# First convolution: residue tiles on two 64-row halves, issued in twos

## The diff under test

Each residue gets 16 rows in place of 10, so that the 8 residues of a group fill 128 rows. Residues are laid so that even ones lie on rows 0 to 63 and odd ones on rows 64 to 127; a residue tile reads only the 64 rows of its half, for weights and input. Four weight sets serve where eight did, with a mask of their own. Two residue tiles that follow each other always lie on different halves, and the table issues all 16 in eight twos: the single one of place 7 goes to place 10. The unused rows' weights are zeroed; one constant more is loaded.

```diff
--- before.py
+++ after.py
@@ -20,7 +20,8 @@
 Q = SAMPLES // (STRIDE0 * RES0)
 SPAN = STRIDE0 * RES0
 HALF = RES0 // 2
-XR = HALF * TAPS0
+PITCH = 16
+XR = HALF * PITCH
 PAIRS = B // 2
 N = 2 * Q
 BLK = Q // 2
@@ -60,8 +61,8 @@
 
 
 
-EXTRA = {0: "< z c", 1: "pc", 2: "", 3: "a0", 4: "pb a1", 5: "a2 l l", 6: "a3", 7: "l", 8: "", 9: "l l",
-         10: "l a4", 11: "a5", 12: "", 13: "< l l c a6 l l", 14: "< l l c", 15: "", 16: "l l a7",
+EXTRA = {0: "< z c", 1: "pc", 2: "", 3: "a0", 4: "pb a1", 5: "a2 l l", 6: "a3", 7: "", 8: "", 9: "l l",
+         10: "l l a4", 11: "a5", 12: "", 13: "< l l c a6 l l", 14: "< l l c", 15: "", 16: "l l a7",
          17: "< l l a8 c"}
 ATT = 9
 
@@ -69,6 +70,12 @@
 def residue(k):
 
     return (k + 2) % RES0
+
+
+def place(r):
+
+
+    return r // HALF, r % 2 * (HALF // 2) + r % HALF // 2
 
 
 def order(slots, first, last, with_next, with_att):
@@ -115,7 +122,7 @@
 
 
 def audio_tower(nc, xt, w0, wc, aff, projw, projb, wqkv, bq, bkv, wproj, bproj, wr, br, w1, b1, w2, b2,
-                ident, center, ones, onesc, gmask, rmask, amask, valid, bmask, tri, iota, ids, select, partm,
+                ident, center, ones, onesc, gmask, rmask, mmask, amask, valid, bmask, tri, iota, ids, select, partm,
                 xs_dram, yc_dram, yu_dram, out):
     with ExitStack() as ctx:
         def sb(name, shape, dt=F32):
@@ -145,6 +152,7 @@
         partm_sb = sb("partm_sb", [P, 2])
         gmask_sb = sb("gmask_sb", [XR, XR])
         rmask_sb = sb("rmask_sb", [XR, HALF])
+        mmask_sb = sb("mmask_sb", [XR, HALF // 2])
         ones_pp = sb("ones_pp", [P, P])
         amask_sb = sb("amask_sb", [P, C2])
         valid_sb = sb("valid_sb", [P, 1])
@@ -162,8 +170,8 @@
 
         QP = Q + 1
         sizes = [RES0 * 2 * QP, 8 * 2 * QP, 4 * 2 * QP, 2 * 2 * QP, 2 * Q, 2 * T5, 2 * T6]
-        views = {"wcv": (P, NTAP, C), "center_sb": (P, P), "w0c": (P, HALF, TAPS0), "w0t": (XR, P),
-                 "w0r": (XR, HALF, P), "projw_sb": (P, C2), "projb_sb": (P, C2), "wqkv_sb": (P, 2, 3 * C2),
+        views = {"wcv": (P, NTAP, C), "center_sb": (P, P), "w0c": (P, HALF, PITCH), "w0t": (XR, P),
+                 "w0r": (XR, HALF // 2, P), "projw_sb": (P, C2), "projb_sb": (P, C2), "wqkv_sb": (P, 2, 3 * C2),
                  "bkv_sb": (P, 2 * C2), "wproj_sb": (P, 2, C2), "bproj_sb": (P, C2), "xnorm": (XR, 2, N),
                  "vv": (P, 2, BLK), "y0": (P, 2, BLK), "na": (P, BLK), "nb": (P, BLK), "c2": (P, 2, BLK), "d2": (P, 2, BLK),
                  "rstd": (P, BLK), "rest": (P, BLK), "select_f": (P, 4, P), "prx": (P, 4 * 2 * XR),
@@ -324,14 +332,14 @@
         STEPS = 8
         EARLY = 12
         NEWTON = 9
-        N_WLOADS = 31
+        N_WLOADS = 32
 
         yu = w1_all[:, 0:PAIRS * C2].rearrange("p (j n) -> p j n", j=PAIRS)
 
         @block.sync
         def _(sp):
             for dst, src in [(id_sb[:], ident), (ones_sb[:], onesc), (gmask_sb[:], gmask), (rmask_sb[:], rmask),
-                             (ones_pp[:], ones), (center_sb[:], center), (amask_sb[:], amask),
+                             (mmask_sb[:], mmask), (ones_pp[:], ones), (center_sb[:], center), (amask_sb[:], amask),
                              (valid_sb[:], valid), (bmask_sb[:], bmask),
                              (tri_sb[:], tri), (iota_sb[:], iota), (ids_sb[:], ids),
                              (select_f, select), (partm_sb[:], partm), (wcv[:, 0:TAP0[7], :], wc), (wcv[:, TAP0[7], :], ident),
@@ -353,10 +361,11 @@
                 for r in range(RES0):
                     lo = STRIDE0 * r
                     k = min(TAPS0, SPAN - lo)
-                    p0 = (r % HALF) * TAPS0
-                    sp.dma_start(xin[p0:p0 + k, r // HALF, :], cols[lo:lo + k, :]).then_inc(load_x, 16)
-                over = xt[0:TAPS0 - STRIDE0, bass.ds(i * N, N)].rearrange("p (b q) -> p b q", b=2)
-                sp.dma_start(xin[XR - (TAPS0 - STRIDE0):XR, 1, :].rearrange("p (b q) -> p b q", b=2)[:, :, 0:Q - 1],
+                    h, j = place(r)
+                    p0 = j * PITCH
+                    sp.dma_start(xin[p0:p0 + k, h, :], cols[lo:lo + k, :]).then_inc(load_x, 16)
+                over = xt[0:TAPS0 - k, bass.ds(i * N, N)].rearrange("p (b q) -> p b q", b=2)
+                sp.dma_start(xin[p0 + k:p0 + TAPS0, h, :].rearrange("p (b q) -> p b q", b=2)[:, :, 0:Q - 1],
                              over[:, :, 1:Q]).then_inc(load_x, 16)
 
             sp.wait_ge(xin_inited, 1)
@@ -576,18 +585,19 @@
                 nc.vector.memset(spare(), 0.0).then_inc(ycopy_done, 1)
             nc.vector.memset(spare(), 0.0).then_inc(steps_v, 1)
             nc.vector.tensor_copy(select_sb[:], select_f)
+            link(nc.vector.memset(w0c[:], 0.0))
             link(nc.vector.tensor_reduce(wmean[:], wcv[:], AX_X, ALU.add))
             link(nc.vector.tensor_scalar(wmean[:], wmean[:], 1.0 / C, None, ALU.mult))
             nc.vector.tensor_tensor(wcv[:], wcv[:], wmean[:].unsqueeze(2).to_broadcast([P, NTAP, C]),
                                     ALU.subtract).then_inc(w_center, 1)
             dve.wait_ge(w0_ps, 1)
-            link(nc.vector.tensor_copy(w0c[:], ps_a[:, 0:TAPS0].unsqueeze(1).to_broadcast([P, HALF, TAPS0])))
+            link(nc.vector.tensor_copy(w0c[:, :, 0:TAPS0], ps_a[:, 0:TAPS0].unsqueeze(1).to_broadcast([P, HALF, TAPS0])))
             nc.vector.memset(spare(), 0.0).then_inc(w0_done, 1)
             dve.wait_ge(w0_ps, 2)
             link(nc.vector.tensor_tensor(gram[:], ps_a[0:XR, 0:XR], gmask_sb[:], ALU.mult))
             link(nc.vector.tensor_copy(w0t[:], ps_a[0:XR, P:2 * P]))
-            for r in range(HALF):
-                last = nc.vector.tensor_scalar(w0r[:, r, :], w0t[:], rmask_sb[:, r:r + 1], None, ALU.mult)
+            for m in range(HALF // 2):
+                last = nc.vector.tensor_scalar(w0r[:, m, :], w0t[:], mmask_sb[:, m:m + 1], None, ALU.mult)
             last.then_inc(w0_done, 1)
             LINK0 = links[0]
             ATT_LINKS = 7
@@ -611,8 +621,8 @@
                 then(nc.vector.scalar_tensor_tensor(d, a, 1.875, y, ALU.add, ALU.mult))
                 then(nc.vector.scalar_tensor_tensor(a, d, -0.5, d, ALU.mult, ALU.mult))
                 then(nc.vector.tensor_tensor(c, a, v, ALU.mult))
-                wide = [BLK, 4 * 2 * HALF, TAPS0]
-                nc.vector.scalar_tensor_tensor(prx[0:BLK].rearrange("p (m k) -> p m k", k=TAPS0),
+                wide = [BLK, 4 * 2 * HALF, PITCH]
+                nc.vector.scalar_tensor_tensor(prx[0:BLK].rearrange("p (m k) -> p m k", k=PITCH),
                                                c.unsqueeze(2).to_broadcast(wide), 1.5,
                                                d.unsqueeze(2).to_broadcast(wide), ALU.add, ALU.mult).then_inc(prstd_ready, 1)
 
@@ -1054,7 +1064,9 @@
                     pe.wait_ge(xn_ready, i + 1)
                 else:
                     pe.wait_ge(l0_gelu, i * RES0 + k - 1)
-                mm(ps_l0[:, k % 2, 0:N], w0r[:, r % HALF, :], xnorm[:, r // HALF, :], start=True, stop=True).then_inc(l0_ready, 1)
+                h, j = place(r)
+                rows = slice(XR // 2 * (j // 4), XR // 2 * (j // 4 + 1))
+                mm(ps_l0[:, k % 2, 0:N], w0r[rows, j % 4, :], xnorm[rows, h, :], start=True, stop=True).then_inc(l0_ready, 1)
 
             def need(i, slots, s, first):
 
@@ -1288,7 +1300,7 @@
     f = np.float32
     p = np.arange(P)
     ident = np.eye(P, dtype=f)
-    rows = np.arange(XR) // TAPS0
+    rows, taps = np.arange(XR) // PITCH, np.arange(XR) % PITCH
     amask = np.zeros((P, C2), f)
     amask[:, 0:P] = (p[:, None] // HEAD == p[None, :] // HEAD) * HEAD ** -0.5
     amask[0:CB, P:] = amask[0:CB, 0:CB]
@@ -1301,6 +1313,7 @@
         "onesc": np.full((P, QUAD), 1.0 / P, f),
         "gmask": ((rows[:, None] == rows[None, :]) / P).astype(f),
         "rmask": (rows[:, None] == np.arange(HALF)[None, :]).astype(f),
+        "mmask": ((rows[:, None] % 4 == np.arange(4)[None, :]) & (taps[:, None] < TAPS0)).astype(f),
         "amask": amask,
         "valid": (p % PAD6 < T6).astype(f)[:, None].copy(),
         "bmask": ((p[:, None] // PAD6 == np.arange(2)[None, :]) & (p[:, None] % PAD6 < T6)).astype(f),
```

## The computation

```python
CONVS = [(128, 10, 5)] + [(128, 3, 2)] * 4 + [(128, 2, 2)] * 2
h = x[:, None, :]                                  # x: (64, 20000) f32
for w, g, b, s in zip(conv_ws, ln_gs, ln_bs, strides):
    h = _conv1d(h, w, s)                           # 'VALID'
    h = jnp.swapaxes(h, -2, -1)
    h = _fp32_layernorm(h, g, b)                   # over the 128 channels
    h = jnp.swapaxes(h, -2, -1)
    h = jax.nn.gelu(h, approximate=False)
norm_h = _fp32_layernorm(jnp.swapaxes(h, 1, 2), fln_g, fln_b)
h = norm_h @ proj_w + proj_b                       # then attention and the expert layer
```

## Where the time went without the edit

| | before |
|---|---|
| time, median of 3 (lowest to highest) | 3249.74 us (3242.91 to 3254.03) |
| span of the profiled execution | 3366.4 us |
| mean granted TensorE clock, whole span | 0.944 |
| busy, share of span: PE / PEld / DVE / ACT / POOL | 88% / 49% / 73% / 43% / 5% |
| 100 to 2680 us: PE busy / DVE busy / ACT busy of 2580 us | 2526.83 / 2193.41 / 1322.98 us |
| 100 to 2680 us: granted TensorE clock | 1.00 |

### One profiled run, no edit

How to read it: one execution, slowest core, us unless ns; L and a number is a source line. 1 busy time by engine, 2 the same in 40 slices (tenths; PEclk the granted TensorE clock), 3 DMA queues, 4 the chain that set the end, 5 groups by cost and what they waited for, 6 DMA issues and landing times.

```text
span 3366.4 us, 61852 instructions
## 1 busy us (share of the span) xinstructions
PE 2978.1 (88%) x16246; PEld 1662.8 (49%) x16247; DVE 2464.6 (73%) x9970; ACT 1457.3 (43%) x2622; POOL 175.9 (5%) x210
## 2 busy tenths in 40 slices
PE   6999999999999999999999999999999742958850
PEld 2444554444444455454444444454454322957850
DVE  1888888888888888888888888888888743622331
ACT  1455455555555555555555555554555310212210
POOL 1000000000000000000000000000000003032020
PEclk9999999999999999999999999999999855978885
DMA  4000000000000000000000000000000013112121
GB/s 125 5 5 4 4 4 4 6 6 6 4 4 4 4 4 4 4 4 4 4 4 4 4 4 4 4 4 4 4 4 1 1 47 108 36 56 60 41 51 46
DMA packets 59365, 59.25 MB, mean 18 GB/s; under 512 B 12265, under 2 KB 54985, under 8 KB 59025
## 3 DMA queue, kind: packets, MB, share of 16 engines
q1 hardware_dynamic: 53008, 44.78, 5.1%
q0 software_dynamic: 6144, 12.59, 1.4%
HBM read 35.80 MB, written 21.53 MB: 17 GB/s over the span
## 4 chain that ended last, share of the span: by engine, by line
issue 75%; PE 14%; DVE 5%; another core or an unknown queue 2%; DVEq 1%; POOL 1%; SPq 0%; ACT 0%; POOLq 0%; DMA 0%
PE ps_r L1239 3%; PE ps_y L1101 2%; PE ps_l L1229 1%; PE ps_l L1230 1%; PE ps_l L1057 1%; PE ps_y L1229 1%; PE ps_y L1230 1%; POOL trs L439 1%; SPq L346 0%; DVEq L1006 0%; DVE pool L690 0%; PE ps_r L1121 0%; DVEq L998 0%; PE ps_v L1112 0%
## 5 line engine op out<-in xcount | busy, mean ns | idle before, releaser
L1101 PE MATMUL ps_y<-pool 128*128 128x500 f32 (+2 forms) x3228 | 1503.4, 580 | 11.6 <-ACT pool L512 6.9
L512 ACT ACTIVATE pool<-pool,aff_sb 128x500 f32<-128x500 f32 (+2 forms) x549 | 425.4, 775 | 1102.1 <-DVE pool L690 1102.1
L1101 PEld LDWEIGHTS ps_y<-pool 128*128 128x128 f32 x3228 | 553.5, 191 | 533.9 <-issue 488.8
L690 DVE TENSOR_TENSOR pool<-pool,ps_r 128x500 f32<-128x500 f32 (+2 forms) x582 | 356.3, 612 | 267.8 <-PE ps_r L1121 180.2
L1057 PE MATMUL ps_l<-pool 80*128 80x500 f32 x1024 | 504.7, 612 | 1.3 <-DVE pool L630 1.3
L501 ACT ACTIVATE pool<-ps_l,aff_sb 128x500 f32<-128x500 f32 x512 | 379.4, 768 | 87.6 <-PE ps_l L1057 81.2
L1121 PEld LDWEIGHTS ps_r<-parts,select_sb 128*128 128x128 bf16 x2328 | 162.3, 97 | 358.2 <-DVE parts L742 186.6
L521 ACT ACTIVATE pool<-ps_y 128x500 f32<-128x500 f32 (+2 forms) x582 | 304.7, 523 | 41.0 <-PE ps_y L1101 35.2
L523 ACT ACTIVATE pool<-ps_y 128x500 f32<-128x500 f32 (+2 forms) x582 | 308.8, 531 | 0.0
L1057 PEld LDWEIGHTS ps_l<-pool 80*128 80x128 f32 x1024 | 185.5, 193 | 191.8 <-issue 171.2
L1121 PE MATMUL ps_r<-parts,select_sb 128*128 128x125 bf16 (+2 forms) x2328 | 212.7, 213 | 64.0 <-DVE parts L742 63.9
(11 more groups left out here) (218 smaller groups left out, 3379.5 us busy)
## 6 DMA issues: line engine op xcount, KB each, us to landing
pool<-in_xt SPq DMA_DIRECT2D x480, 19.5 KB
xs_dram<-zrow SPq DMA_DIRECT2D x31, 192.0 KB, 2.9
pool<-xs_dram SPq DMA_DIRECT2D x62, 96.0 KB
pool<-in_w SPq DMA_DIRECT2D x8, 576.0 KB
yc_dram<-pool SPq DMA_DIRECT2D x34, 96.0 KB
pool<-in_w SPq DMA_DIRECT2D x8, 384.0 KB
out_dram<-h SPq DMA_DIRECT2D x8, 372.0 KB
yu_dram<-pool SPq DMA_DIRECT2D x28, 96.0 KB
```

Of the source, the lines that this page charges most:

```text
L512: nc.scalar.activation(dst, src, ACT.Identity if layer == 7 else ACT.Gelu, bias=aff_sb[:, 1, layer:layer + 1], scale=aff_sb[:, 0, layer:la ...
L690: nc.vector.tensor_tensor(nrm[:, k % 2, 0:n], ycp[:, k % LAG, 0:n], ps_r[:, k % 2, 0:n], ALU.mult).then_inc(norm_done, 1)
L1101: last = mm(ps_y[:, s % 2, 0:n].rearrange("p (b q) -> p b q", b=2), wcv[:, TAP0[layer] + k, :], rows[k], start=(k == 0), stop=(k == len(ro ...
```

## Measured

Change in run time: +0.39%.

| | before | after |
|---|---|---|
| time, median of 15 runs (lowest to highest) | 3250.84 us (3239.16 to 3254.03) | 3261.53 us (3254.64 to 3270.53) |
| ratio after to before, 95% interval | | 1.0039 (1.0028 to 1.0049) |
| 300 to 2400 us: PE busy / DVE busy of 2100 us | 2065.64 / 1785.51 us | 1976.76 / 1777.73 us |
| mean round of the pair loop (30 rounds) | 81.43 us | 81.83 us |

The kernel became slower by 0.39%, some 11 us. The mean round is the time between VectorE's first multiply for the second pair and for the last one, over 30: (2521.2 - 78.44) / 30 before and (2530.1 - 75.06) / 30 after. The spans of the two profiled executions (3366.4 and 3258.6 us) don't show the change: up to the last of those multiplies they differ by 9 us, and what follows, which the change leaves alone, took 845 us in one and 728 us in the other.

A forecast was written before the change was run, and what follows sets the result against it. TensorE was taken to set the pace, busy 2526.83 of 2580 us in the pair loop. A gain of 3.8 less 0.5 us a round, by 31 rounds 102 us, plus perhaps 2, gave 3145 us, range 3085 to 3210.

The forecast's parts named there:

- two f32 residue tiles on separate 64-row halves, issued one behind the other (a two), stream together: TensorE, pair loop: tiles on separate halves with own PSUM banks overlap, costing about 0.9 us in place of 1.68.
- TensorE sheds some 6 us a round: Pair loop: with residue tiles streaming two at once, TensorE's work falls by some 6 us in each round.
- Not all that TensorE sheds reaches the end: Pair loop: VectorE goes nearly in step with TensorE, so somewhat over half counts, 3.8 us a round.
- The longer spread of the inverse root: VectorE's Newton result, spread to 1024 elements in place of 640: 0.83 us becomes about 1.3, costing 0.5 us a round.
- The sum, 3.3 us net a round: Pair loop: 3.8 us gained against 0.5 us for the spread; by 31 rounds, 102 us.
- another 2 us for the first pair's tiles: First pair's residue tiles: may give another 2 us beyond the 31 rounds.
- all 8.4 us as waiting at the multiply: VectorE, pair loop: it waits only 8.4 us of a round, all taken to be at its multiply.
- The strongest way to the other side: f32 halves do not overlap, TensorE sheds nothing, only the longer spread is left: 3265 us; slower has chance 0.07.

## Looking back

### Why the prediction was wrong

The main cause: the change removed three VectorE instructions ahead of the pair loop, and with the loop's code three instructions earlier each jump back from the end of the loop's body to its start waits for one more 8 KB load of code. VectorE's wait at the loop head grew from 2.93 to 5.58 us, TensorE stood 2.99 us a round behind it, and at 2.76 us a round (81.83 with the code moved, 79.07 with it put back) that took back all of the 2.36 us that the change had won. With three small memsets, which do no work for the result, put back ahead of the loop the same kernel took 3174.0 us in place of 3261.53, 2.4% faster than the kernel before; and the kernel before, with its loop code moved by the same three instructions, took 3367.91 us in place of 3253.96.

Point by point:

- That two f32 residue tiles on separate 64-row halves, issued one behind the other (a two), stream together: right. A two takes 1.04 us, not 1.68 or 1.78. It was put at 0.9, from instructions of 0.42 us; those of the 64-row tiles take 0.52 us, one alone (1524.78 to 1525.31 us, the first of a two whose second tile came later) as well as two at once.
- TensorE sheds some 6 us a round (eight twos): too much. Before, the seven twos and the two single tiles of a round held it for 13.94 us. After, five twos at 1.04, one at 1.14 and two at 1.63 and 1.69 us make 9.66, so 4.28 us are shed. The two slow ones follow soon on another two, and the second tile must wait until ScalarE has read the bank of the tile two before it. In the changed kernel with three memsets put back, ScalarE's GELUs of one two and the start of the next two on TensorE show this:

```profile
1554.66 1.43 ACT L510 ACTIVATE pool<-ps_l,aff_sb 128x500 f32<-128x500 f32 x2 [0.35 <-PE ps_l L1071]
```

```profile
1555.54 1.70 PE L1071 MATMUL ps_l<-pool 64*128 64x500 f32 x4
1557.17 2.17 PE L1115 MATMUL ps_y<-pool 128*128 128x124 f32 x6
```

  The GELUs end at 1556.09 us, 0.55 us after the next two began, and the second tile of that two starts at 1556.14 us. In the changed kernel itself the weight load for the second tile of such a two, at 1525.38 us, is shown waiting 0.30 us for that GELU.
- Not all that TensorE sheds reaches the end, since VectorE goes nearly in step: right, and 3.8 of the 6 us a round were counted. Measured, with the loop's code at its old place in both: 82.02 us a round with the residue tiles over all 128 rows, 79.07 on the halves, so 2.95 of the 4.28 us.
- The longer spread of the inverse root costs 0.5 us a round: about right. The instruction went from 0.826 to 1.224 us, and all of the change but the halves and the moved code cost 0.59 us a round (82.02 less the 81.43 of the kernel before); the spread's part of that was not measured alone.
- The sum, 3.3 us net a round, another 2 us for the first pair's tiles, and 3145 us: without the moved code it would have been 2.36 us a round (81.43 less 79.07) and 3174.0 us, inside the range of 3085 to 3210 us that was given. The 2 us can't be read: the multiply from which the rounds are counted started between 67.06 and 78.70 us in the five traces, and earliest where nothing streamed together.
- The step that failed is a term that the sum put at nothing without a reason, the jump back: it held only instructions that run in the loop, and took the loop's code to cost the same wherever it lies. In its place the runs show 2.65 us a round more wait at VectorE's loop head (2.93 to 5.58). The row with VectorE's waits before read "issue 2.9" beside the waits for TensorE, and the prediction counted all 8.4 us as waiting at the multiply that a faster TensorE could use. 2.9 of them were the jump back, which no work on TensorE shortens, and which three instructions fewer ahead of the loop nearly doubled.
- The strongest way to the other side was said to be halves that don't overlap, at 3265 us. The measured 3261.53 us came near that by accident: the halves did overlap, and the loss came from the jump back.

That the wait is for code is shown by its moving with three VectorE instructions, in both directions and in both kernels, and by one load more inside it: between 300 and 2400 us each of the 79 jumps back in the three kernels with the loop's code at its old place waited 2.91 to 3.21 us with one load inside, and each of the 51 in the two kernels with it three instructions earlier 5.03 to 5.58 us with two. VectorE started again 1.2 to 1.7 us after the last of these loads had ended, in all 130. No record names the engine that a load was for, where the blocks begin the trace doesn't tell, and other distances than three were not tried. The Trainium skill, "Runtime: NRT & Kernel Launch", section "Instruction fetch mechanics", says that fetching runs ahead in order only, and that a taken branch whose target is not among the blocks held must wait for a load. The trace agrees, with 2.93 and 5.58 us at each jump back; it shows loads of 8 KB in the loop (1.27 MB in 155), where that page of the Trainium skill has blocks of 16 KiB. Loads of 16 KB stand in the trace of the kernel before too, 18 on another queue (0.29 MB), but none between 300 and 2400 us.

On the halves, the Trainium skill, "TensorE: Matmul & The Clock Gate", section "Part 3: Packing small matmuls — row/col tiling", says that matmuls on different row groups run at the same time, with about 4 ns from one to the next. The trace agrees: 7 ns lie between the starts of the two tiles' first instructions, and two at once take the 0.52 us of one alone. What it costs is the longer instruction, 0.52 us where most of the 80-row tiles' took 0.42; what makes it longer was not tried.

### What to carry to other kernels

Before a change to a looped kernel is priced, look at each engine's first instruction of the body: a wait there that ends in "issue", with instruction loads inside it, is the price of the jump back. Here it depended on where the code lies, and three instructions removed ahead of the loop moved it from 2.93 to 5.58 us a round. When a sound change gives nothing, compare the instruction queue's packets per round before judging the change, and move the loop by a few instructions that do nothing, as three memsets did here. Matmuls that stream together also need the readers of the PSUM banks they write to be done sooner: two of the eight twos here still took 1.63 and 1.69 us for that reason. Place them so that their banks are free.

### What was unexpected of the hardware

Where the loop's code lay, by three instructions, decided 88 us of 3260 in one kernel and 114 us in the other. The same kind of stall cost TensorE its clock in nearly every round of one kernel and hardly ever in the other: after a wait of 2.33 us in the kernel before with its code moved, the granted clock fell to 0.50 for some 3 us, and it did so 24 times in the 25 rounds between 300 and 2400 us; after 2.99 us in the changed kernel it stayed at 1.00, here in stretches of its trace:

```profile
1542.00:1546.00 4.00, 1.15 (x3) 0.19 (x1) 1.50 (x7) 0.79 (x2) 0.00 (x0) 1.00 0.01 4
1546.00:1548.00 2.00, 1.86 (x6) 0.85 (x7) 1.93 (x9) 0.96 (x3) 0.00 (x0) 1.00 0.00 0
```

It fell once in the changed kernel's 26 rounds, at 643 us, after a wait of 2.77 us. So the length of the wait alone does not decide it; what does was not tried.
